# Node degrees from windows of the sorted edge list, and the first layer's node stage in two passes

**Profile.** The page is one execution under the profiler, slowest core; times in us unless marked ns, Lnnn a source line. Parts: engine busy times, 40 slices in busy tenths (PEclk is TensorE's granted clock), DMA queues, the critical chain, the costliest instruction groups (busy, mean ns, idle before and its releaser), DMA issues. The chain is left out here.

```text
span 2083.7 us, 38100 instructions
## 1 busy us (share of the span) xinstructions
PE 1895.8 (91%) x12346; PEld 1146.1 (55%) x12346; DVE 1225.8 (59%) x2759; ACT 828.4 (40%) x1921; POOL 377.9 (18%) x415
## 2 busy tenths in 40 slices
PE   3457979999999999999978999999999987898997
PEld 3443545555555555555533445444544466787886
DVE  8996666666666666666631444444444556554443
ACT  2903765566556566566530222222222222222221
POOL 3404400000000000000000121112111223335665
PEclk9999989999999999999999999999999999999998
DMA  8801213323323323323355455445554466776884
GB/s 257 115 0 39 78 42 145 150 90 146 146 84 153 146 84 153 144 86 151 141 193 229 170 182 205 182 169 179 195 194 169 172 203 200 261 240 225 273 278 137
DMA packets 103785, 333.72 MB, mean 160 GB/s; under 512 B 15576, under 2 KB 75952, under 8 KB 97448
## 3 DMA queue, kind: packets, MB, share of 16 engines
q1 hardware_dynamic: 76060, 276.60, 37.0%
q0 software_dynamic: 18928, 45.29, 7.6%
q10 hardware_dynamic: 8732, 11.05, 1.7%
HBM read 201.60 MB, written 141.23 MB: 165 GB/s over the span
## 5 line engine op out<-in xcount | busy, mean ns | idle before, releaser
L1191 PE MATMUL bank<-parts,counts 128*128 128x512 f16 x2401 | 642.2, 378 | 0.0
L1191 PE MATMUL bank<-parts,counts_again 128*128 128x512 f16 x2401 | 539.5, 381 | 18.7 <-DMA counts_again<-counts_table 10.8
L1338 ACT ACTIVATE counts<-bank 128x392 f16<-128x392 f32 x800 | 395.1, 497 | 310.8 <-PE bank L1254 304.1
L1191 PEld LDWEIGHTS bank<-parts,counts_again 128*128 128x128 f16 x2401 | 233.7, 99 | 287.4 <-issue 15.0
L590 DVE TENSOR_TENSOR rows_lo<-pair_keys,iota_lo 128x2048 bf16<-128x2048 bf16 x200 | 245.0, 1225 | 238.1 <-PE bank L1254 238.0
L1254 PEld LDWEIGHTS bank<-rows_hi,rows_lo 128*128 128x128 bf16 x3200 | 228.0, 99 | 204.4 <-issue 26.8
L1254 PE MATMUL bank<-rows_hi,rows_lo 128*128 128x98 bf16 x3200 | 278.3, 210 | 11.9 <-DVE rows_hi L590 11.1
L454 POOL DMA_INDIRECT first_rows<-route_rows,route_spot_i x49 | 48.3, 986 | 1325.6 <-DVE tokens L445 1317.7
L1191 PEld LDWEIGHTS bank<-parts,counts 128*128 128x128 f16 x2401 | 192.2, 96 | 103.2 <-issue 0.6
L590 DVE TENSOR_TENSOR rows_hi<-pair_keys,iota_hi 128x1568 bf16<-128x1568 bf16 x200 | 193.5, 967 | 0.0
L742 PE MATMUL bank<-onehot_hi,onehot_lo 128*128 128x49 bf16 x1568 | 75.5, 218 | 92.4 <-DVE onehot_hi L590 92.4
(11 more groups left out here) (259 smaller groups left out, 2070.8 us busy)
## 6 DMA issues: line engine op xcount, KB each, us to landing
counts_table<-counts SPq DMA_DIRECT2D x25, 3136.0 KB, 9.2
counts_again<-counts_table SPq DMA_DIRECT2D x24, 3136.0 KB, 11.8
counts_again<-expert_pack SPq DMA_DIRECT2D x60, 898.0 KB, 5.8
res_tile<-res_table SPq DMA_DIRECT2D x98, 128.0 KB, 2.1
rows<-first_rows SPq DMA_DIRECT2D x30, 260.0 KB, 5.0
rows<-second_rows SPq DMA_DIRECT2D x30, 258.0 KB, 5.8
res_table<-res_tile SPq DMA_DIRECT2D x49, 128.0 KB
res_table<-res_next SPq DMA_DIRECT2D x49, 128.0 KB, 6.2
```

The costliest lines, as they stand in the source:

```text
L1191: mm = nc.tensor.matmul(acc[:, 0:2 * dim], lhs, rhs, start=s == 0, stop=s == tiles)
L1338: nc.scalar.activation(counts[:, b, :, :].rearrange("p s (o n) -> p o s n", o=2)[:, :, :, q * QUAD:(q + 1) * QUAD], bank[4 + q % 4][:, 0:Q ...
```

**Starting point.**

| | us |
|---|---|
| median of 3 runs | 2083.03 |
| the profiled execution | 2085.65 |
| its span | 2083.7 |
| busy: PE / DVE / ACT / POOL | 1895.8 / 1225.8 / 828.4 / 377.9 |

**Reference program.**

```
x (6250, 256)     src, dst (200000,), sorted by dst
deg  = segment_sum(1, dst) + 1           dis = rsqrt(deg)          (one loop edge per node)
y    = layernorm(x)
for l in 0, 1:
    h   = y @ W[l]
    agg = segment_sum(dis[src] * dis[dst] * h[src], dst) + b[l]
    y   = relu(agg + y @ resW + resb)
x = x + y
x = x + experts(layernorm(x))            two of six experts of three matmuls each, by a router
```

**Patch.** The first two blocks become one. The list is padded to 1568 columns and only every eighth edge is counted, in 7 steps of the same shapes. The count of those heads that lie ahead of a node, times 8 and less 7, gives the start of a window of 64 edges that holds all edges of the node unless they are too many. Source and target are packed into one 32-bit word, the packed list is stored, and GpSimd fetches each node's window from it. Edges of the window whose target is another node get a key that matches nothing; the degree is the number of edges whose target matches. The layer norm's sums come from `bn_stats` on VectorE by groups of tiles, and ScalarE only centres the rows. The product of a tile is split: a first pass over the tiles makes the residual, a second one the messages, once degrees are there. Residual rows stay in the memory of the message parts and are stored seven tiles at a time. The flag is now set when the last slot of a window belongs to its node, and the other way computes exact degrees first. The core of the diff, without the lines that it removes from the two blocks above, with "..." for lines left out:

```diff
-    cols = -(-edges // P)
+    HEAD = 8
+    HIST = 28
+    cols = -(-edges // (P * HEAD * HIST)) * HEAD * HIST
+    head_cols = cols // HEAD
...
+        LOADS = ((0, 4), (4, 18), (18, 30), (30, tiles))
+        GROUPS = ((0, 4), (4, 8), (8, 12), (12, 18), (18, 24), (24, 30), (30, 36), (36, 42), (42, tiles))
...
+        HEAD_STEPS = head_cols // HIST
+        HIST_BEFORE = (None, 2, 4, 7, 9, 11, 13)
+        OFFSETS_BEFORE = 15
+        NORMS_BEFORE = 21
+        KEYS_AFTER_RES = (34, 44)
+        KEYS_AFTER_H = (9, 17, 27)
+        FLAG_AFTER_H = 33
...
-                sp.wait_ge(pad_stored, 16)
-                sp.wait_ge(dst_stored, 16)
+                sp.dma_start(both_w[:, 0, :, dim:2 * dim], res_w.rearrange("(k p) d -> p k d", p=P)).then_inc(res_w_loaded, 16)
+                sp.dma_start(bias_sum[:, :, :], gnn_b.partition_broadcast(P)).then_inc(res_w_loaded, 16)
+                sp.dma_start(res_bias[:, :], res_b.partition_broadcast(P)).then_inc(res_w_loaded, 16)
+                sp.dma_start(dst_sb[0:P - 1, cols:cols + 1], bass.AP(tensor=dst.tensor, offset=dst.offset + cols, ap=[[cols, P - 1], [1, 1]]), allow_slow_non_contiguous=True).then_inc(src_loaded, 16)
+                sp.wait_ge(packed_ready, 1)
+                sp.dma_start(packed_edges.rearrange("(p c) -> p c", c=cols), src_sb[:, :]).then_inc(packed_stored, 16)
+                for n in range(STORES):
+                    at = slice(n * 7, (n + 1) * 7)
+                    sp.wait_ge(res_ready, at.stop)
+                    sp.dma_start(rows_of(res_table[0], tiles)[:, at, :], res_rows[:, at, :]).then_inc(res_stored[n >= EARLY_STORES], 16)
+                sp.wait_ge(res_stored[0], 16 * EARLY_STORES)
+                sp.wait_ge(res_stored[1], 16 * (STORES - EARLY_STORES))
...
+                link(nc.gpsimd.memset(zero_rows[:, :, :], 0.0))
+                pool.wait_ge(packed_stored, 16)
+                pool.wait_ge(starts_ready, 1)
+                pool.sem_inc(pool_link, 1)
+                edge_list = packed_edges.rearrange("(a n) -> a n", a=1)
+                for t in range(tiles):
+                    pool.indirect_dma_start(windows[:, t, :], None, edge_list, bass.IndirectOffsetOnAxis(ap=start_i[:, t:t + 1], axis=1)).then_inc(fetched[t // BATCH], 16)
...
+                def centre(t):
+                    act.wait_ge(stats_made, 2 * group_of(t) + 1)
+                    nc.scalar.activation(feat[:, t, :], feat[:, t, :], ACT.Identity, bias=row_mean[:, t:t + 1]).then_inc(centred, 1)
...
+                def high(t):
+                    act.wait_ge(h_ready, t + 1)
+                    act.wait_ge(scales_ready, t // BATCH + 1)
+                    if t == 0:
+                        act.wait_ge(res_stored[0], 16 * EARLY_STORES)
+                    if t == 7 * EARLY_STORES:
+                        act.wait_ge(res_stored[1], 16 * (STORES - EARLY_STORES))
+                    nc.scalar.activation(parts[:, t, 0:dim], h_bank(t)[:, 0:dim], ACT.Copy, scale=message_scale[:, t:t + 1]).then_inc(high_ready, 1)
+                def middle(t):
+                    act.wait_ge(rest_ready, t + 1)
+                    nc.scalar.activation(parts[:, t, dim:2 * dim], rest[:, t % 2, :], ACT.Copy, scale=LOW).then_inc(middle_ready, 1)
...
+                deviations(0)
+                for t in range(tiles):
+                    if t + 2 < tiles:
+                        centre(t + 2)
+                        if group_of(t + 2) != group_of(t + 1):
...
+                    high(t)
+                    if t >= 1:
+                        middle(t - 1)
+                    if t >= 1 and keys_after_h(t - 1) is not None:
+                        keys_copy(keys_after_h(t - 1))
...
-                def count(b, first, last):
+                def count_heads(s):
+                    pe.wait_ge(onehots_ready, s + 1)
                     for u in range(HIST):
-                        mm = nc.tensor.matmul(bank[0][:, 0:tiles], onehot_lo[:, b, u // 2, :, u % 2], onehot_hi[:, b, u // 2, :, u % 2],
-                                              start=first and u == 0, stop=last and u == HIST - 1)
+                        mm = nc.tensor.matmul(bank[4][:, 0:tiles], onehot_lo[:, s % 2, u // 2, :, u % 2], onehot_hi[:, s % 2, u // 2, :, u % 2],
+                                              start=s == 0 and u == 0, stop=s == HEAD_STEPS - 1 and u == HIST - 1)
...
+                def residual(t):
                     pe.wait_ge(turned_out, t + 1)
                     if t >= 2:
-                        pe.wait_ge(messages_ready, t - 1)
                         pe.wait_ge(res_ready, t - 1)
                     for k in range(K2):
-                        mm = nc.tensor.matmul(bank[t % 2][:, :], turned[:, t % 2, k * P:(k + 1) * P], both_w[:, 0, k, :], start=k == 0, stop=k == K2 - 1)
+                        mm = nc.tensor.matmul(bank[t % 2][:, 0:dim], feat[:, t, k * P:(k + 1) * P], both_w[:, 0, k, dim:2 * dim], start=k == 0, stop=k == K2 - 1)
                     mm.then_inc(products_ready, 1)
+                def message(t):
+                    if t == 0:
+                        pe.wait_ge(gnn_w_loaded, 16 * 3)
+                    if 2 <= t < 4:
+                        pe.wait_ge(res_ready, tiles + 2 - t)
+                    if t >= 4:
+                        pe.wait_ge(rest_ready, t - 3)
+                    for k in range(K2):
+                        mm = nc.tensor.matmul(h_bank(t)[:, 0:dim], feat[:, t, k * P:(k + 1) * P], both_w[:, 0, k, 0:dim], start=k == 0, stop=k == K2 - 1)
+                    mm.then_inc(h_ready, 1)
...
-                    products(t)
-                    if t == 1:
-                        pe.wait_ge(starts_ready, 2)
-                        pe.wait_ge(norms_read, 1)
-                        nc.tensor.matmul(bank[6][:, 0:3], ones[:, :], disorder[:, :], start=True, stop=True).then_inc(flag_summed, 1)
-                    if t == 2:
-                        pe.wait_ge(flag_read, 1)
+                    if t in HIST_BEFORE:
+                        count_heads(HIST_BEFORE.index(t))
+                    if t == OFFSETS_BEFORE:
+                        pe.wait_ge(heads_ready, 1)
+                        nc.tensor.matmul(bank[4][:, 0:2 * pairs], upper[:, :], heads[:, :], start=True, stop=True).then_inc(ones_summed, 1)
+                        nc.tensor.matmul(bank[5][:, 0:2 * pairs], ones[:, :], heads[:, :], start=True, stop=True).then_inc(ones_summed, 1)
+                    if t == NORMS_BEFORE:
+                        pe.wait_ge(squares_ready, 1)
+                        for l in range(layers):
+                            for k in range(K2):
+                                mm = nc.tensor.matmul(bank[6 + l][:, :], ones[:, :], w_squares[:, l, k, :], start=k == 0, stop=k == K2 - 1)
+                            mm.then_inc(ones_summed, 1)
+                    residual(t)
                     if t + 2 < tiles:
                         turn(t + 2)
-                    if keys_due(t) is not None:
-                        turn_keys(keys_due(t))
...
+                def head_onehots(s):
+                    at = slice(s * HIST, (s + 1) * HIST)
+                    if s >= 2:
+                        dve.wait_ge(hist_used, s - 1)
+                    onehot_rows(onehot_lo[:, s % 2, :, :, :], head_lo[:, at], iota_lo, HIST, P)
+                    onehot_rows(onehot_hi[:, s % 2, :, :, :], head_hi[:, at], iota_lo, HIST, tiles).then_inc(onehots_ready, 1)
...
+                def stats(g):
+                    a, b = GROUPS[g]
+                    st, at = row_stats[:, a:b, :], slice(a, b)
+                    dve.wait_ge(x_loaded[load_of(a)], 16 * (2 if load_of(a) == len(LOADS) - 1 else 1))
+                    for t in range(a, b):
+                        ins = nc.vector.bn_stats(row_stats[:, t, :], feat[:, t, :])
+                    link(ins)
+                    nc.vector.tensor_tensor(row_sum[:, at], st[:, :, 1], st[:, :, 4], ALU.add)
+                    nc.vector.tensor_tensor(row_gap[:, at], st[:, :, 1], st[:, :, 4], ALU.subtract)
+                    link(nc.vector.tensor_tensor(row_var[:, at], st[:, :, 2], st[:, :, 5], ALU.add))
+                    nc.vector.tensor_scalar(row_mean[:, at], row_sum[:, at], -0.5, None, ALU.mult).then_inc(stats_made, 1)
+                    link(nc.vector.tensor_tensor(row_gap[:, at], row_gap[:, at], row_gap[:, at], ALU.mult))
+                    nc.vector.scalar_tensor_tensor(row_var[:, at], row_gap[:, at], dim / 4.0, row_var[:, at], ALU.mult, ALU.add).then_inc(stats_made, 1)
...
+                def residual(t):
+                    if t == GROUPS[group_of(t)][0]:
+                        a, b = GROUPS[group_of(t)]
+                        dve.wait_ge(roots_ready, ROOTS.index(("rows", group_of(t))) + 1)
+                        link(nc.vector.reciprocal(rstd[:, a:b], rstd[:, a:b]))
+                    dve.wait_ge(products_ready, t + 1)
```

(162 more changed lines are left out.)

531 lines of the change are left out of this document (247 added, 284 removed).

**Effect.** Run time went down by 4.3%.

The changed kernel takes 1997.51 us (median of 9 runs, 1988.82 to 2003.99); the kernel before took 2086.19 us in the same comparisons (10 runs, 2081.75 to 2090.43). The ratio is 0.9568, 95% interval 0.955 to 0.9587: 88.7 us less. The direction was as predicted; the time lies 24.5 us above the predicted 1973 us and just above the range, which ended at 1996.

The account below looks back on a forecast made before the run. Work before the first copy of keys bounds: VectorE's pass one (102 us from 11.5) and a 58 us second pass give about 174 us, queue losses 183, 110 us earlier than before; hence 1973 us, range 1955 to 1996.

Parts of the forecast that it names:

- That counting lies wholly on the path, and nothing behind the preparation changes: Ahead of the first copy of keys: 49 of 56 counting steps go, 140.7 us of VectorE; time behind it stays.
- GpSimd ends near the same time as the passes and may hold the block a little: Merged block: 49 fetches, some 63 us from near 65 us, then weight copies, ending near 174 us.
- my sum: Merged block: VectorE's pass one about 102 us from 11.5 us, second pass 58 us, first copy of keys about 174 us.
- VectorE has 102 us of work in pass one and sets its length: Pass one, from 11.5 us: statistics, residuals, keys, packing, order check and bounds make about 102 us of VectorE.
- Some will be lost to in-order queues: Merged block: queues tuned by tile numbers lose some more, moving the copy of keys from about 174 to 183 us.
- The second pass takes 58 us: Pass two: ScalarE's two operations a tile and key copies take about 50 us; handovers make it 58.
- The windows might overflow and send both layers the other way: Strongest way to slower (0.04): edges reach a window's last slot, from 57 edges on; some 11,200 us in all.

Follow-up runs that it names:

- six kernels: Those issuing GpSimd's copies behind the fetches: the change (1997.51 us), statistics earlier (1992.39), four banks (1992.54), both (1986.82), SyncE's loads (1981.94), eightfold rows (2124.42).

**Why the prediction was right in direction and 24.5 us short.**

The main cause of the measured outcome is the counting that VectorE no longer does. The kernel before made one-hot rows of all edges in 56 steps, 160.7 us with no idle time before them; the changed kernel makes 7 steps, 20.2 us, and its preparation (all work ahead of the first copy of keys) ends at 203.25 us instead of 293.35 us. With the rows of each of the seven steps made eight times over, so that VectorE did 142.0 us of them again, the kernel took 2124.42 us: 126.9 us more than the change and 40 us more than before. So the merged block, with the counting it saves put back in this place, is no gain; the 140 us saved pay for its new work and waits.

- **That counting lies wholly on the path, and nothing behind the preparation changes.** Right. The preparation is 90.1 us shorter, the median 88.7 us, and the rest of the span differs by 4.4 us in the two profiles (1790.4 and 1794.8 us), less than the 15 us by which single runs of the change differ.

- **GpSimd ends near the same time as the passes and may hold the block a little.** This is the first of two steps that failed. I summed its fetches (63 us from 65 us on), let the issuing of its copies follow without a price, and left out the time that the copies take to land. The fetches began at 73.5 us (63.3 us once ScalarE's late loads were issued by SyncE), and the last copy was issued at 171 us. The 256 KB copies of expert weights landed 19.7 us after their issue in the median and the last 128 KB one 29.0 us after, with the DMA engines busy all the time (share 1.02 during pass two). All other engines were done at 190.4 us, the last of the copies landed at about 199.5 us, and the next stage began at 203.25 us. With the copies issued ahead of the fetches, in time in which GpSimd had nothing to do, the wait before the first copy of keys fell from 13.33 to 1.44 us and the kernel took 1984.77 us, 12.7 us less (10 us by the ratios to before) and inside the predicted range of 1955 to 1996 us. And with both passes done at 171.5 us, about where my sum had them, by four banks for the residual products and earlier statistics, the next stage still began at 194.8 us, 12 us later than predicted.

In the kernel before, the same copies were issued under the counting and had landed long before the end, so it had no such wait; but its trace shows the price that I left out. GpSimd issued them from 40.6 to 74.1 us, and the DMA engines stayed busy until about 100 us, some 26 us longer (busy tenths from 50 to 110 us, 1.5 us each):

```profile
DMA  9999999999998999999979899899954310000000
```

By these rows an estimate of GpSimd's path is 65 us and 63 us of fetches, 34 us of issuing and 26 us of landing: 188 us, beyond the 183 us predicted. Which instruction at the end of the block waits is not seen in a trace and stays open.

- **VectorE has 102 us of work in pass one and sets its length.** This is the second step that failed, and the larger term: I had pass one end at 113.5 us (11.5 and 102), and it ended at 138.8 us. The work was less than counted (87.7 us busy from 10.3 to 138.7 us); the rows that I read gave no price for the statistics, the packing, the order check and the bounds in that count, and the statistics, put at 30 us, took about 26 us. What failed is the reading that work sets the length: the pass took 128.4 us, and VectorE idled for 40.7 us of it. VectorE, the busiest, was busy for 68% of that time; each engine waited for another. Three parts show. At the front, ScalarE issued loads until 31 us and only then centred its first tile; the first residual came at 37.9 us. With the late loads issued by SyncE it came at 28.4 us, the second pass began 10.0 us earlier, and the kernel took 1981.94 us. In the middle, TensorE could be only two tiles ahead of VectorE; with four banks for the residual products the second pass also began 10.0 us earlier. And statistics made just ahead of their tiles held ScalarE's centring; made three tiles earlier, alone, they only moved the wait to TensorE (the second pass began 2.2 us later), and together with four banks the second pass began 19.0 us earlier, at 119.7 us, and VectorE's waits for residual products fell from 27.2 to 9.8 us.

- **Some will be lost to in-order queues.** Right in kind; the 9 us set aside for it (183 us forecast for the copy of keys, where the sum gave 174 us) were too few against 40.7 us of idle VectorE. But it cost less than it seems. With four banks both passes ended 10 us earlier and the kernel took 1992.54 us, 5.0 us less than the change and not told from it by the intervals; with four banks and earlier statistics the passes ended 19 us earlier and the median fell by 10.7 us, with intervals that still overlap. The wait for GpSimd grew in return, from 13.33 to 16.03 and 23.69 us. Over six kernels the next stage followed GpSimd's last issue by 26 to 32 us, wherever the passes ended. An earlier end of the passes by itself therefore counts only in part. Issuing ScalarE's late loads from SyncE moved both, the start of the fetches by 10.2 us and the end of the passes by 10.0 us, and gave 15.6 us (12 us by the ratios).

- **The second pass takes 58 us.** It took 51.7 us, 6 us less. I had counted about 50 us of ScalarE's work and 8 us of handovers; ScalarE was busy for 41.1 us, so it was the work that was put too high, and for 10.6 us of the pass it stood idle.

- **The windows might overflow and send both layers the other way.** It did not happen: the sums by count matrices ran as before.

In one line: predicted 183 us for the first copy of keys, measured 203.25 us, so 20 of the 24.5 us lie ahead of it. Pass one ended 25 us after my sum (138.8 against 113.5 us), pass two gave 6 us back, the end of the block cost 11 us more than the 2 us it took before, and 9 us had been set aside.

**What to carry to other kernels.**

When a block of several engines is merged or shortened, price every engine's queue to its last landing, GpSimd's transfers included, and ask what the block's end will wait for once the long engine is gone: work that was hidden under it comes out. Transfers that nothing in the block needs belong ahead of those that something waits for, where the issuing engine is idle anyway. Where no engine is busy for nearly all of a stretch (here the busiest was for 68%), its length is not the sum of the busiest one's work, and freeing one wait by itself may only move it.

**What the runs showed of the hardware.**

The copies of expert weights (256 KB each, memory to memory, issued by GpSimd) landed 19.7 us after issue in the median, where a load of 128 KB on the same queue at its start landed after 3.4 us. Copies of the same size took longer the later they were issued, 10.7 us for the first and 25.2 us in the median for the last four: most of the time is that of the queue ahead, not of the copy. The Trainium skill, "DMA: Bandwidth & Descriptors", section "Anatomy of one DMA — SWDGE (gpsimd) path", gives a fit of about 2.0 us and bytes over 436e3 for one transfer of GpSimd's, by which a 256 KB one would take an estimate of 2.6 us; the trace doesn't agree for copies that stand in line, and its 19.7 us decide.

A queue of an engine that also computes is not free. ScalarE's issue of one short load of 106 KB took 6.26 us behind four others, all before its first operation (start us, length us):

```profile
10.25 11.04 ACTq L805 DMA_DIRECT2D feat<-in_x_dram  x4
21.32 6.26 ACTq L806 DMA_DIRECT2D feat<-in_x_dram  x1
27.61 2.76 ACTq L808 DMA_DIRECT2D both_w<-in_L_gnn_W_dram  x2
30.40 0.65 ACTq L809 DMA_DIRECT2D both_w<-in_L_gnn_resW_dram  x1
31.08 1.28 ACT L813 ACT_TABLE_LOAD   x1 [31.08 <-issue]
32.37 0.91 ACT L813 ACTIVATE feat<-feat,row_mean 128x256 f32<-128x256 f32 x2
```

TensorE pays twice for waits. In the gap before the copy of keys, where it did nothing, the granted clock fell to 0.50, the lower of its two levels (1.2 of 2.4 GHz), and in pass one, with its many waits, it was 0.92 in the mean. There a residual product took 2.08 us behind a wait of 4.13 us, in a stretch at 0.50, and 1.03 us in a stretch at 1.00 (the products, then the two stretches with the granted clock as the third number from the end):

```profile
76.03 2.08 PE L900 MATMUL bank<-both_w,feat 128*128 128x256 f32 x4 [4.13 <-ACT feat L823]
104.46 1.03 PE L900 MATMUL bank<-both_w,feat 128*128 128x256 f32 x4
...
76.00:78.00 2.00, 1.97 (x5) 1.51 (x6) 0.00 (x0) 2.00 (x2) 1.42 (x2) 0.50 0.14 25
104.00:106.00 2.00, 2.00 (x13) 1.69 (x13) 1.84 (x5) 1.39 (x4) 1.70 (x2) 1.00 0.64 210
```

The Trainium skill, "TensorE: Matmul & The Clock Gate", section "Part 1: The HAM clock gate (the "warmup" mystery)", says that idling is what lowers the clock and that full and half rate are its only levels; the trace agrees, with 1.00 in pass two and 0.50 in the idle gap.
